# Layer passes spread evenly over the steps, and one table split on another engine

## What was changed

GpSimd splits the table of the third hot chunk, in the middle of its first chunk of gathers, in place of VectorE. The first tile's one-hots and those of the second tile's first chunk are all made by VectorE; ScalarE made five of them. The row numbers of the later gathers are found one chunk at a time, from group 8 on, in place of all at group 24. The passes of the layers run on from tile to tile, one in each step of the later tiles; after three whole passes the next one that neither begins nor ends a sum is split into two halves of 256 batch rows, which take two steps. Six of the seven passes of the first quarter of layer one of the last tile are thereby done beside that tile's own steps; the seventh comes after the last product.

```diff
...
@@ -118,12 +120,14 @@
     for k, (n, of) in enumerate(first_tile()):
         group(n, of)
         plan.extend(steps[k])
+    steps = beside_later_tiles()
     for n in range(1, TILES):
-        steps = steps_of(n)
-        for k, of in enumerate(later_tile(n)):
+        for of in later_tile(n):
             group(n, of)
-            plan.extend(steps[k])
+            plan.extend(next(steps))
     plan.extend(("z", g, 0, 0) for g in range(len(groups) - SUMS_BEHIND, len(groups)))
+
+    plan.append(("hid1", TILES - 1, 0, (Z_BLOCKS - 1, None)))
     return plan, groups
 
 
@@ -147,7 +151,7 @@
             (3, 2): (47, (2, 2, 2, 2, 1, 1))}
 FIRST_TURN_AT = {0: (0, 3), 7: (0, 4), 12: (0, 5), 19: (0, 6), 26: (0, 7), 33: (0, 8), 40: (0, 9)}
 
-ROWS_FOUND_AT = 24
+ROWS_FOUND_FROM = 8
 
 FIRST_BLOCK_TURN_AT = {52: (1, 3), 56: (1, 4)}
 
@@ -168,34 +172,55 @@
 
 def on_act(n, c, k):
 
-    few = {(0, 1): (3,), (0, 2): (1, 5), (1, 0): (1, 5), (1, 1): (2, 6), (1, 2): (2, 6)}
+    few = {(1, 1): (2, 6), (1, 2): (2, 6)}
     return k in (few.get((n, c), ()) if n < 2 else (1, 4, 7))
-
 
 
 
 TURN_AT = {n: {5: 6, 6: 12, 7: 17, 8: 25, 9: 33} if n < TILES - 1 else {5: 9, 6: 15, 7: 22, 8: 29, 9: 37}
            for n in range(1, TILES)}
 NEXT_TURN_AT = {3: 41, 4: 45}
-LAYERS = {("hid1", 0): (3, (1,) * 7), ("hid1", 1): (11, (1,) * 7), ("hid1", 2): (19, (1,) * 7),
-          ("hid1", 3): (27, (1,) * 7), ("hid2", 0): (35, (1,) * 4), ("hid2", 1): (39, (1,) * 4),
-          ("out", 0): (44, (1, 1))}
-
-
-def steps_of(n):
-
-    steps = [[] for _ in later_tile(n)]
-    for c, k in TURN_AT[n].items():
-        steps[k].append(("block", n, c, 0))
-    if n + 1 < TILES:
-        for c, k in NEXT_TURN_AT.items():
-            steps[k].append(("block", n + 1, c, 0))
-    for (kind, m), (first, counts) in LAYERS.items():
-        done = 0
-        for k, many in enumerate(counts):
-            steps[first + k] += [(kind, n - 1, m, done + x) for x in range(many)]
-            done += many
-    return steps
+
+WHOLE_PASSES = 3
+
+
+def passes():
+
+
+    for n in range(TILES):
+        for kind, parts, sums in (("hid1", HID1 // P, Z_BLOCKS), ("hid2", HID2 // P, HID1 // P)):
+            for m in range(parts):
+                for t in range(sums):
+                    if n == TILES - 1 and t == Z_BLOCKS - 1:
+                        return
+                    yield kind, n, m, t, 0 < t < sums - 1
+        yield "out", n, 0, 0, False
+
+
+def spread_passes():
+
+    whole = 0
+    for kind, n, m, t, can_split in passes():
+        if kind == "out":
+            yield [(kind, n, m, (x, None)) for x in range(HID2 // P)]
+        elif whole >= WHOLE_PASSES and can_split:
+            yield [(kind, n, m, (t, 0))]
+            yield [(kind, n, m, (t, 1))]
+            whole = 0
+        else:
+            yield [(kind, n, m, (t, None))]
+            whole += 1
+
+
+def beside_later_tiles():
+
+    layers = spread_passes()
+    for n in range(1, TILES):
+        turns = {k: (n, c) for c, k in TURN_AT[n].items()}
+        if n + 1 < TILES:
+            turns |= {k: (n + 1, c) for c, k in NEXT_TURN_AT.items()}
+        for k, _ in enumerate(later_tile(n)):
+            yield next(layers, []) + ([("block", *turns[k], 0)] if k in turns else [])
 
 
 PLAN, GROUPS = work()
...
...
...
@@ -484,11 +512,23 @@
                     else:
                         pool.wait_ge(turned, BLOCK_TURN[n, c] + 1)
 
+            def split_last():
+
+                at = blocks_of(HOT - 1)
+                pool.wait_ge(raw_loaded[HOT - 1], 16)
+                nc.gpsimd.tensor_tensor(rest[:, at], raw[:, at], piece[0][:, at],
+                                        ALU.subtract).then_inc(rest_made_pool, 1)
+                pool.wait_ge(rest_made_pool, 1)
+                nc.gpsimd.tensor_tensor(low[:, at], rest[:, at], piece[1][:, at],
+                                        ALU.subtract).then_inc(lo_made_pool, 1)
+
             pool.wait_ge(ids_loaded, 16)
             for c in range(HOT, CHUNKS):
                 q = turns_to(0, c) - 1
                 await_slot(q)
                 for s in range(PER):
+                    if c == HOT and s == SPLIT_BEFORE:
+                        split_last()
                     field = FIELD[PER * c + s]
                     for b in range(BT):
                         nc.gpsimd.indirect_dma_start(
...
@@ -627,11 +668,11 @@
                     dve.wait_ge(prod_made, PAIRS_BEFORE[groups_to(n - 2)])
                 nc.vector.transpose(et(n, c), rows[:, q % ROW_SLOTS].rearrange("p b d -> p (b d)")).then_inc(turned, 1)
 
-            def find_rows():
-                dve.wait_ge(cold_ids_loaded, 32)
-                for c in range(COLD):
-                    nc.vector.tensor_scalar(row_of[:, c, :], cold_ids[:, c, :], base[:, c:c + 1], None,
-                                            ALU.add).then_inc(rows_known, 1)
+            def find_rows(c):
+                if c == 0:
+                    dve.wait_ge(cold_ids_loaded, 32)
+                nc.vector.tensor_scalar(row_of[:, c, :], cold_ids[:, c, :], base[:, c:c + 1], None,
+                                        ALU.add).then_inc(rows_known, 1)
 
             split(FIRST[0], 0, first_loaded[0])
             compare(0)
@@ -645,14 +686,14 @@
                     j = HOT_STEP[n, c, k] + AHEAD_DVE
                     if j < len(HOT_STEPS):
                         tile, chunk, row_block = HOT_STEPS[j]
-                        if tile == 0 and chunk > 0 and row_block == 0:
+                        if tile == 0 and 0 < chunk < HOT - 1 and row_block == 0:
                             split(blocks_of(chunk), chunk + 1, raw_loaded[chunk])
                         if not ON_ACT[j]:
                             compare(j)
                 elif kind == "t":
                     products(n)
-                    if n == ROWS_FOUND_AT:
-                        find_rows()
+                    if ROWS_FOUND_FROM <= n < ROWS_FOUND_FROM + COLD:
+                        find_rows(n - ROWS_FOUND_FROM)
                 elif kind == "block":
                     block_turn(n, c)
 
@@ -661,7 +702,10 @@
             def look_up(n, c, k):
                 j = HOT_STEP[n, c, k]
                 if k == 0:
-                    pe.wait_ge(lo_made, c + 1 if c == 0 else c + 2)
+                    if c == HOT - 1:
+                        pe.wait_ge(lo_made_pool, 1)
+                    else:
+                        pe.wait_ge(lo_made, c + 1 if c == 0 else c + 2)
                     pe.wait_ge(aux_taken, JOB["hot", n, c])
                 if k == FIRST[1].start and c == 0 and n == 0:
                     pe.wait_ge(lo_made, 2)
@@ -731,17 +775,23 @@
                 last.then_inc(aux_filled, 1)
 
 
-            def hid1(n, m, t):
+            def batch_rows(half):
+                return slice(0, TB) if half is None else slice(half * TB // 2, (half + 1) * TB // 2)
+
+            def hid1(n, m, t, half):
+                rows_b = batch_rows(half)
                 for q in range(PER):
                     at = slice(m * P + q * DIM, m * P + (q + 1) * DIM)
-                    last = nc.tensor.matmul(aux_ps[q * DIM:(q + 1) * DIM, :], w1[:, t, at], z_place(n, t),
-                                            start=(t == 0), stop=(t == Z_BLOCKS - 1), tile_position=(0, q * DIM))
+                    last = nc.tensor.matmul(aux_ps[q * DIM:(q + 1) * DIM, rows_b], w1[:, t, at],
+                                            z_place(n, t)[:, rows_b], start=(t == 0), stop=(t == Z_BLOCKS - 1),
+                                            tile_position=(0, q * DIM))
                 return last
 
-            def hid2(m, t):
+            def hid2(m, t, half):
+                rows_b = batch_rows(half)
                 for q in range(PER):
                     at = slice(m * P + q * DIM, m * P + (q + 1) * DIM)
-                    last = nc.tensor.matmul(aux_ps[q * DIM:(q + 1) * DIM, :], w2[:, t, at], h1[:, t, :],
+                    last = nc.tensor.matmul(aux_ps[q * DIM:(q + 1) * DIM, rows_b], w2[:, t, at], h1[:, t, rows_b],
                                             start=(t == 0), stop=(t == HID1 // P - 1), tile_position=(0, q * DIM))
                 return last
 
@@ -761,7 +811,25 @@
                                             tile_position=(0, q * DIM))
                 return last
 
-            for kind, n, c, k in PLAN:
+            def layer(kind, n, m, t, half):
+                if t == 0 and half != 1:
+                    pe.wait_ge(aux_taken, JOB[kind, n, m])
+                if kind == "hid1" and m == 0 and half != 1:
+                    if n == 0 and t == 0:
+                        pe.wait_ge(mlp_loaded, 16 * 5)
+                    if t == 0:
+                        pe.wait_ge(dense_loaded[n], 16)
+                    pe.wait_ge(z_taken, Z_ORDER[n, t] + 1)
+                if kind == "hid1":
+                    last = hid1(n, m, t, half)
+                elif kind == "hid2":
```

(72 more changed lines are left out.)

## The computation

```python
e = jnp.stack([tbl_0[ids[:, 0]], ..., tbl_39[ids[:, 39]]], axis=1)      # 2048 x 40 x 32
vi, vj = e[:, _I_IDX, :], e[:, _J_IDX, :]                               # 780 pairs i < j
z = jnp.einsum('bke,kef,bkf->bk', vi, W, vj)                            # 2048 x 780
h = jnp.concatenate([z, dense_ctx], axis=1)                             # + 16
h = jnp.maximum(h @ W_top1 + b_top1, 0.0)                               # 512
h = jnp.maximum(h @ W_top2 + b_top2, 0.0)                               # 256
y = h @ W_top3                                                          # 1
```

## Where the time went without the edit

| what | before |
|---|---|
| median of 3 runs | 657.98 us (657.37 to 659.66) |
| the profiled execution | 658.21 us, span 656.4 us |
| TensorE busy | 633.1 us (96%) |
| VectorE busy | 527.2 us (80%) |
| ScalarE busy | 161.0 us (25%) |
| GpSimd busy | 432.3 us (66%) |
| chain that ended last | TensorE 93%, ScalarE 3%, VectorE 2%, issue 2%, DMA 1% |

### Its profile

One profiled execution on the slowest core, in us unless ns is written; L12 is line 12 of the kernel. 1 busy time (PEld: TensorE's weight loads), 2 busy tenths in 40 slices (PEclk: granted clock), 3 DMA queues, 4 the chain that ended last, 5 costly groups with the idle time before them and its releaser, 6 DMA issues.

```text
span 656.4 us, 13899 instructions
## 1 busy us (share of the span) xinstructions
PE 633.1 (96%) x6164; PEld 182.8 (28%) x6164; DVE 527.2 (80%) x513; ACT 161.0 (25%) x184; POOL 432.3 (66%) x452
## 2 busy tenths in 40 slices
PE   4679999999999999999999999999999999999998
PEld 1323333333333222222222222222222222222243
DVE  6759889999998988888889788878888888888800
ACT  2678677568560000000010000000100000000001
POOL 4777777777777777777777777777777777700000
PEclk9789999999999999999999999999999999999999
DMA  8923131201012311101111110111111110100000
GB/s 225 323 41 82 33 59 18 44 14 16 14 16 67 106 15 16 15 14 14 14 14 16 15 15 14 14 15 14 15 15 14 17 14 15 14 4 2 1 0 0
DMA packets 24204, 22.50 MB, mean 34 GB/s; under 512 B 8320, under 2 KB 22544, under 8 KB 24016
## 3 DMA queue, kind: packets, MB, share of 16 engines
q0 software_dynamic: 14336, 7.37, 8.5%
q1 hardware_dynamic: 9392, 13.76, 7.2%
q10 hardware_dynamic: 416, 0.49, 0.5%
HBM read 21.58 MB, written 0.01 MB: 33 GB/s over the span
## 4 chain that ended last, share of the span: by engine, by line
PE 93%; ACT 3%; DVE 2%; issue 2%; DMA 1%; ACTq 0%; DVEq 0%
PE z_ps L716 29%; PE t_ps L695 27%; PE aux_ps L737 11%; PE aux_ps L672 10%; PE t_ps L700 7%; PE t_ps L749 4%; PE aux_ps L744 3%; PE t_ps L753 1%; ACT onehot L528 1%; DVE prod L618 1%; DMA numbers_raw<-in_hot 1%; ACT onehot L531 1%; PE aux_ps L729 1%; PE aux_ps L759 0%; DVE onehot L604 0%
## 5 line engine op out<-in xcount | busy, mean ns | idle before, releaser
L507 POOL DMA_INDIRECT rows<-in_tables,row_of x336 | 318.6, 948 | 102.4 <-issue 102.1
L618 DVE TENSOR_TENSOR prod<-t_ps,et_odd 128x1024 f32<-128x1024 f32 x180 | 207.5, 1201 | 40.1 <-PE t_ps L695 37.9
L618 DVE TENSOR_TENSOR prod<-t_ps,et_even 128x1024 f32<-128x1024 f32 x180 | 207.5, 1198 | 31.3 <-PE t_ps L695 27.7
L716 PE MATMUL z_ps<-prod,pick_sb 128*32 128x512 f32 x1560 | 212.9, 605 | 0.0
L494 POOL DMA_INDIRECT rows<-in_tbl,ids_all x112 | 113.4, 1013 | 41.2 <-issue 33.8
L695 PE MATMUL t_ps<-et_hot,w 32*128 32x512 f32 x704 | 103.7, 640 | 0.7 <-ACT et_even L558 0.7
L716 PEld LDWEIGHTS z_ps<-prod,pick_sb 128*32 128x32 f32 x1560 | 31.6, 108 | 154.6 <-DVE prod L618 105.9
L528 ACT ACTIVATE onehot<-ids,numbers_raw 128x1024 bf16<-128x1024 int16 x54 | 61.5, 1139 | 26.6 <-PE aux_ps L672 25.1
L672 PE MATMUL aux_ps<-onehot,numbers_raw 128*32 128x512 bf16 x392 | 46.1, 403 | 15.1 <-DVE onehot L604 8.4
L531 ACT ACTIVATE onehot<-onehot 128x1024 bf16<-128x1024 bf16 x54 | 57.1, 1057 | 1.7
L604 DVE TENSOR_SCALAR onehot<-ids,numbers_raw 128x2048 bf16<-128x2048 int16 (+1 forms) x77 | 53.1, 727 | 4.0 <-PE aux_ps L672 4.0
(11 more groups left out here) (45 smaller groups left out, 300.0 us busy)
## 6 DMA issues: line engine op xcount, KB each, us to landing
ids<-in_hot_ids SPq DMA_DIRECT2D x12, 512.0 KB, 6.4
rows<-in_tables,row_of POOLq DMA_INDIRECT x336, 2.4
rows<-in_tbl,ids_all POOLq DMA_INDIRECT x112, 2.4
w<-in_w SPq DMA_DIRECT2D x1, 1792.0 KB, 7.4
w<-in_pairs SPq DMA_DIRECT2D x2, 576.0 KB, 10.5
w<-in_pairs SPq DMA_DIRECT2D x2, 448.0 KB, 8.5
numbers_raw<-in_hot SPq DMA_DIRECT2D x1, 640.0 KB, 9.5
w<-in_pairs SPq DMA_DIRECT2D x2, 320.0 KB, 7.2
```

The costliest lines, as they stand in the source:

```text
L507: nc.gpsimd.indirect_dma_start(rows[:, q % ROW_SLOTS, b, first:first + DIM], None, x["tables"], bass.IndirectOffsetOnAxis(ap=row_of[:, c - ...
L618: nc.vector.tensor_tensor(prod[:, g % PROD_SLOTS, 2 * half:2 * half + size, :], ps[:, 0:size, :], et(n, right).unsqueeze(1).to_broadcast([ ...
L716: last = nc.tensor.matmul(z_ps[col * DIM:(col + 1) * DIM, :], pick[:, slot, :], prod[:, g % PROD_SLOTS, u, :], start=(g == column[0]), sto ...
```

## Expected

The gathers were taken as the limit: of 12 us won before VectorE's last turn, about 6 pass; with 5.2 us at the end that makes 11 us. Forecast 647 us, range 642 to 654, faster 0.92.

## On the chip

The edit saved 0.52% of the run time.

The changed kernel takes 655.6 us, the kernel before 658.1 us, medians of 7 executions each; the ratio is 0.9948 (95% interval 0.9932 to 0.9963). One execution of the changed kernel ran at a lower granted clock and took 715.7 us; the ratio leaves it out. The kernel became 0.5% faster, where 647 us was forecast. The profiled execution took 653.96 us, with a span of 652.2 us against 656.4 before.

The account below looks back on a forecast made before the run.

Parts of the forecast that it names:

- The start: First tile's look-up: moving five one-hots to VectorE and two splits off it wins 6 us, after some give-back.
- The later tiles: Three later tiles: 89 whole passes, 50 halves at about 2.45 us and 3 small ones; 389.5 against 395.6, saving 6 us.
- The end: After the last tile's steps: six passes are taken into that tile, so the end loses 5.2 us.
- The gathers: Up to VectorE's last turn: 11 us free, less 5 for GpSimd's split; about 6 of 12 us won pass.
- A wait was taken to cap the lead: At VectorE's last turn: the gathers as limit let only about 6 of the 12 us won before it pass.
- The rival: Later tiles: 50 half passes all last 2.92 us, body grows by 20 us, kernel takes 667 us; slower given 0.04.

## Looking back

### Why the prediction was wrong: the gathers had least room in the middle, and a wait costs more than its length

The main cause of the small gain: at the turn (VectorE's transposition) of one gathered chunk, the eighth of ten in the third of four tiles, VectorE waits 5.84 us for rows, TensorE stands still 4.79 us and then works 6.7 us at half clock. With 8 of the 448 gathers left out, so that this wait is gone, the changed kernel took 645.7 us, 10 us less; the kernel before didn't gain from the same cut (658.4 us). How the lead over the kernel before runs in the profiled executions, from the starts of VectorE's turns: 6.20 us at the first turn of the second tile, 0.62 at the turn that waits, minus 2.01 at the next one, 1.42 at the last turn, 4.2 at the end of the span (2.4 between the medians).

- **The start was to win 6 us.** It does: 6.20 us. But part of the reason was wrong. Taking the split's 3 us off VectorE was counted as help, at the price of 5 us of GpSimd's time; its two subtractions took 2.33 and 2.66 us, as estimated, but two one-hots that VectorE made beside them took 2.8 and 3.2 us instead of 0.7. With the split alone put back on VectorE the start was 3.96 us faster still and the kernel took 650.7 us. What wins is that ScalarE no longer makes one-hots while TensorE waits for it to empty the bank: beside the same spread passes, with VectorE doing the split, the first turn of the second tile came at 208.12 us with ScalarE's five one-hots and at 200.03 without. These two kernels also find the row numbers at different places, but 7.6 of the 8.1 us are there before either does.
- **The later tiles were to win 6 us, with half passes at about 2.45 us a step.** From the first matmul of the second tile to the first whole-array pass of the end, these 142 steps took 400.8 us before and 407.6 in the changed kernel, 6.8 us more. With the 8 gathers left out they took 398.3, so the steps themselves win 2.6 us, not 6. The forecast had the numbers of steps right and their sizes wrong. From the starts of their matmuls in that run, a step with a half pass lasted 2.54 us on average (2.50 to 2.54 where the changed kernel runs undisturbed), which over 50 of them is 4.3 us more than at 2.45. Other sizes moved less and partly against each other. Of the 3.4 us that are missing about 1 is due to a wait of 1.44 us for rows that is left in that run, at the turn of the fifth chunk of the last tile.
- **The end was to lose 5.2 us.** From the first whole-array pass on it went from 34.66 to 29.88 us, 4.8 us less.
- **The gathers were to let 6 us of the lead pass.** This is the step that failed. None of the lead is left where the end begins, at 622.32 us and before at 621.74. The room was read from the last gather and the last turn, 11 us (12 if the 2.4 us of landing count from a gather's start, as the turn that waits shows: 399.21 to 401.67). But the gathers come at an even pace, some 20 us a chunk, and the turns do not. The kernel before, at the last gather and the turn of that eighth chunk, then of the fifth chunk of the last tile:

```profile
395.36 0.95 POOL L507 DMA_INDIRECT rows<-in_tables,row_of  x1 [0.30 <-issue]
...
402.29 0.70 DVE L628 STREAM_TRANSPOSE et_even<-rows 128x512 f32<-128x512 f32 x1
...
475.30 0.94 POOL L507 DMA_INDIRECT rows<-in_tables,row_of  x1 [0.30 <-issue]
...
481.76 0.70 DVE L628 STREAM_TRANSPOSE et_odd<-rows 128x512 f32<-128x512 f32 x1
```

  With 2.4 us for landing the rooms are 4.5 and 4.1 us, not 11, and the kernel comes to the 4.5 first. In the changed kernel the gathers come 3.84 us later, which leaves 0.7 us there, and 0.62 us is the lead that got through. The second is where a shorter wait comes up once the first is out of the way (1.44 us with the 8 gathers left out, 1.97 with the spread passes alone). The changed start alone, which brings the lead and takes the room, made the kernel slower, 661.7 us for 658.0.
- **A wait was taken to cap the lead, no more.** It did more: TensorE's clock fell after the gap, and from a lead of 0.62 us the kernel was 2.01 us behind one turn later. From the one turn to the other it took 25.65 us, and 22.58 with the 8 gathers left out. With that turn two steps later in VectorE's order (and one in the last tile moved too) the gap was 1.87 us, the half clock lasted 3.4 us, and the kernel took 650.1 us.
- **The rival, halves that cost as much as whole passes (667 us), did not happen.** Its own step times come to 17 us more than before and not 20, so to 664 us. The passes alone, on the old start, took 651.7 us: they carry the gain.

Added up for the profiled executions: the forecast had 6 us from the start, 6 from the later tiles, 6 taken off by the gathers, and 5.2 from the end. Measured are 6.2 from the start, 6.8 lost in the later tiles and 4.8 from the end. Of the later tiles' 6.8, the steps won 2.6 and the waits for rows took 9.3, the difference to the run with 8 gathers left out. So two terms were mis-sized, what the spread passes win and, more gravely, what the gathers take; the direction was right. The first turn of the second tile came 1.0 us later with the 8 gathers left out than in the changed kernel; why isn't shown.

### What to carry to other kernels

A stream that runs beside the critical path at an even pace has its least room wherever its consumers come soonest, so compare landing and use for every piece and not only for the last; then add to both sides what the change does to each. An engine that works in order and waits for a piece some steps before it is needed stops everything behind it; here TensorE, which stood still for it, paid again at the lower clock. Before work is moved to GpSimd, see what VectorE does in those microseconds.

### What the runs showed of the hardware that wasn't expected

- A VectorE comparison of 128x2048 int16 into bf16 took 2.8 and 3.2 us beside GpSimd's fp32 subtractions, and at most 0.76 us in the kernel before (16.5 to 31 us). Beside GpSimd's gathers it did not slow: with the split back on VectorE, 8 of them in a row took 5.39 us, from 16.19 us on, while GpSimd gathered. The Trainium skill, in GPSIMD Engine Reference, section 1 (Specifications), says that GpSimd's SBUF interfaces are shared with VectorE and that there is contention with VectorE instructions in a two-port mode or with two SBUF inputs. The trace agrees that there is contention, and gives it a size that the section doesn't; which mode these comparisons ran in no run here shows.
- After 4.79 us without work TensorE ran for 6.7 us at a granted clock of 0.51, and after a gap of 1.87 us and 1.1 us at full clock for 3.4 us at 0.52. The Trainium skill, in TensorE: Matmul & The Clock Gate, Part 1, knows the same two levels, full and half rate; the trace agrees.
